# Expert tables summed on TensorE, cross attention queries in two products on one ring of two PSUM banks, and the last pair routed inside the second mixture

### Which function is being tuned?

```
x = x + self_attention(norm(x))          # layer 0
x = x + cross_attention(norm(x), ctx)    # 16 heads of 16
x = x + mixture(norm(x))                 # 8 experts, best 2, width 704, and a shared expert
x = x + linear_attention(norm(x))        # layer 1, causal, no softmax
x = x + cross_attention(norm(x), ctx)    # 16 heads of 64:
    q, k, v = x Wq, ctx Wk, ctx Wv;  softmax(q k^T / 8) v;  Wo, bo
x = x + mixture(norm(x))                 # 64 experts, best 8 out of 4 of 8 groups,
    # capacity 256 each in order of tokens, weights normalised; and a shared expert
```

### Which lines change?

It has three parts. In the first mixture the scatter of entries is gone: DVE compares each entry's row and tile number with counting rows, which gives unit vectors, and TensorE sums their products over all tokens in one PSUM bank, so that token and weight tables of all tiles lie in SBUF; two expert matrices more are loaded late. In the second cross attention queries are projected to head width first (P_AT) and then multiplied by Wk with 64 rows a head (Q_AT), nothing is folded ahead, and all small pieces share one ring over banks 6 and 7. The last pair is routed in the second mixture's block, which runs five shared units ahead and puts the pieces of the other three among the first two turns of experts; the shared weights and the turned x are loaded during the attention. Lines without a sign are unchanged; comment lines name the function.

```diff
 # packed_cross_attention
-    Q_AT = {5: 0, 6: 1, 8: 2, 10: 3, 12: 4, 13: 5, 14: 6, 17: 7}
-    V0_AT = {15: 0, 18: 1, 19: 2, 20: 3, 21: 4, 23: 5}
-    V1_AT = {0: 0, 1: 1, 2: 2, 4: 3, 5: 4, 7: 5}
+    P_AT = {5: 0, 7: 1, 11: 2, 12: 3}
+    Q_AT = {14: 0, 15: 1, 19: 2, 21: 3}
+    V0_AT = {17: (0,), 18: (1, 2), 20: (3,), 23: (4,), 25: (5,)}
+    V1_AT = {0: 0, 1: 1, 2: 2, 4: 3, 6: 4, 8: 5}
...
-        ab = Banks(k, 6, 1).plan(list(led.values()))
...
-        at_step = sorted([(n, 0, name) for n, name in own.items()] + [(n, 1, name) for name, n in routed.items()])
-        bb = Ring(k, 7, 1).plan([name for _, _, name in at_step]).ends(TURNS, Routing.PSUM)
+        order = [(X_AT, 0, "xT")] + [(n, 1, f"p{j}") for n, j in P_AT.items()]
+        order += [(n, 2, f"q{r}.{j}") for n, j in Q_AT.items() for r in range(HT)]
+        order += [(n, 3, f"v0.{m}") for n, ms in V0_AT.items() for m in ms]
+        led = [name for _, _, name in order]
+        order += [(n, 4, name) for n, name in own.items()] + [(n, 5, name) for name, n in routed.items()]
+        mr = Ring(k, 6, 2).plan([name for _, _, name in sorted(order)]).ends(TURNS, [*own.values(), *routed])
+        mr.done_in({**{name: -1 for name in led}, **{name: 1 for name in routed}})
...
-                turn(TURNS - 2, True, False, False, False, False)
...
-                def queries(j, t):
...
+                def project(j, t):
                     if j == 0:
-                        ab.wait_moved(pe, t, "xT")
-                    ab.wait_free(pe, f"q{j}", t)
-                    for r in range(2):
+                        mr.wait_moved(pe, t, "xT")
+                    mr.wait_free(pe, f"p{j}", t)
+                    for n in range(2):
                         for c in range(KC):
-                            last = pe.matmul(ab.at(f"q{j}", 128, 2, 2 * S)[:, r, :], wqk[:, c, 2 * j + r, :],
+                            last = pe.matmul(mr.at(f"p{j}", 128, 2, 2 * S)[:, n, :],
+                                             wq[:, c, (2 * j + n) * 128:(2 * j + n + 1) * 128],
                                              xT[:, c].rearrange("p u s -> p (u s)"),
                                              start=(c == 0), stop=(c == KC - 1))
-                    ab.fill_done(last, f"q{j}")
+                    mr.fill_done(last, f"p{j}")
+                def queries(j, t):
+                    mr.wait_moved(pe, t, f"p{j}")
+                    for r in range(HT):
+                        mr.wait_free(pe, f"q{r}.{j}", t)
+                    for n in range(2):
+                        for r in range(HT):
+                            rows = slice(r * A, (r + 1) * A)
+                            last = pe.matmul(mr.at(f"q{r}.{j}", 128, 2, 2 * S)[:, n, :], wkT[rows, 2 * j + n, :],
+                                             short[rows, 2 * j + n, :], start=True, stop=True)
+                            if n == 1:
+                                mr.fill_done(last, f"q{r}.{j}")
...
-                r.turn_x(pe, bb, TURNS - 1)
-                r.logits(pe, bb, TURNS - 1)
-                r.positions(pe, bb, TURNS - 1)
...
+                def move_short(j, t):
+                    mr.wait_full(act, f"p{j}", t)
+                    mr.move_done(act.activation(short[:, 2 * j:2 * j + 2], mr.at(f"p{j}", 128, 2, 2 * S), ACT.Copy,
+                                                scale=scale), f"p{j}")
                 def move_queries(j, t):
-                    ab.wait_full(act, f"q{j}", t)
-                    ab.move_done(act.activation(qT_heads[:, 2 * j:2 * j + 2], ab.at(f"q{j}", 128, 2, 2, S), ACT.Copy),
-                                 f"q{j}")
+                    for r in range(HT):
+                        mr.wait_full(act, f"q{r}.{j}", t)
+                        mr.move_done(act.activation(qT_heads[:, r, 2 * j:2 * j + 2],
+                                                    mr.at(f"q{r}.{j}", 128, 2, 2, S), ACT.Copy), f"q{r}.{j}")
...
-                for c, g in folds:
-                    folding.wait_full(act, f"w{c}{g}", 0)
-                    to = wqk[:, c].rearrange("p (t r) n -> p t r n", r=HT)[:, g // HT * 4:g // HT * 4 + 4, g % HT, :]
-                    folding.move_done(act.activation(to, folding.at(f"w{c}{g}", 128, 4, 128), ACT.Copy, scale=scale),
-                                      f"w{c}{g}")
...
 # dispatch_and_shared
-                pool.wait_ge(table_clear, 16)
-                for ch in range(2):
-                    pool.wait_ge(entries_ready, ch + 1)
-                    pool.sem_inc(passed, 1)
-                    for b in range(ch * CB, ch * CB + CB):
-                        for n in range(2):
-                            if b > 0:
-                                pool.wait_ge(d.sent[n], b * 16)
-                                pool.sem_inc(passed, 1)
-                            pool.indirect_dma_start(
-                                out=d.table, in_=entries[:, b, n, :].bitcast(I32), in_offset=None,
-                                out_offset=bass.IndirectOffsetOnAxis(ap=rows[:, b, n:n + 1].bitcast(U32), axis=0),
-                                bounds_check=d.ROOM * 128 - 1, oob_is_err=False).then_inc(d.sent[n], 16)
...
+                def sum_up(g):
+                    if g == 0:
+                        xb.wait_free(pe, "table", 0)
+                    pe.wait_ge(hot, g + 1)
+                    for n in range(2 * GB):
+                        last = pe.matmul(xb.at("table", 128, 2 * COUNT), row_hot[g % 2][:, n, :],
+                                         entry_hot[g % 2][:, n].rearrange("p v t -> p (v t)"),
+                                         start=(g == 0 and n == 0), stop=(g == B // GB - 1 and n == 2 * GB - 1))
+                    last.then_inc(summed, 1)
+                    if g == B // GB - 1:
+                        pe.wait_ge(summed, B // GB)
+                        pe.sem_inc(xb.filled[xb.bank["table"]], 1)
...
+                    link(dve.tensor_tensor(base[:], ends[:], tiles[:], ALU.subtract))
+                    link(dve.tensor_scalar(base[:], base[:], 128.0, 1.0, ALU.mult, ALU.add))
...
+                    link(dve.tensor_tensor(key[:], key[:], base[:].unsqueeze(1).broadcast_to(wide), ALU.add))
+                    link(dve.tensor_tensor(key[:], key[:], sel[:], ALU.mult))
+                    link(dve.tensor_reduce(slot[:, :, 0], key[:], AX.X, ALU.max))
+                    link(dve.tensor_reduce(slot[:, :, 1], key[:], AX.X, ALU.add))
+                    link(dve.tensor_tensor(slot[:, :, 1], slot[:, :, 1], slot[:, :, 0], ALU.subtract))
...
+                    link(dve.tensor_tensor(match, key[:].unsqueeze(2).broadcast_to(full),
+                                           slot.unsqueeze(3).broadcast_to(full), ALU.is_equal))
+                    link(dve.tensor_tensor(match, match, expd[:].unsqueeze(2).broadcast_to(full), ALU.mult))
+                    link(dve.tensor_reduce(weight, match, AX.X, ALU.add))
...
+                    link(dve.tensor_scalar(tile, slot, -64.5, 1.0 / 128, ALU.add, ALU.mult))
+                    link(dve.tensor_scalar(tile, tile, ROUNDING, None, ALU.add))
+                    link(dve.tensor_scalar(tile, tile, -ROUNDING, None, ALU.add))
+                    link(dve.tensor_scalar(row, tile, -128.0, -1.0, ALU.mult, ALU.add))
+                    link(dve.tensor_tensor(row, row, slot, ALU.add))
...
+                def unit_vectors(g):
+                    bs, n = slice(g * GB, (g + 1) * GB), 2 * GB
+                    if g >= 2:
+                        dve.wait_ge(summed, g - 1)
+                        dve.sem_inc(passed, 1)
+                    def of(values, count):
+                        return values[:, bs].rearrange("p b n -> p (b n)").unsqueeze(2).broadcast_to([S, n, count])
+                    chain.done(dve.tensor_tensor(row_hot[g % 2], row_no[:].unsqueeze(1).broadcast_to([S, n, 128]),
+                                                 of(row, 128), ALU.is_equal))
+                    link(dve.tensor_tensor(tile_hot, tile_no[:, 0:COUNT].unsqueeze(1).broadcast_to([S, n, COUNT]),
+                                           of(tile, COUNT), ALU.is_equal))
+                    for v, values in enumerate((token, weight)):
+                        link(dve.tensor_tensor(entry_hot[g % 2][:, :, v, :], tile_hot, of(values, COUNT), ALU.mult))
+                    dve.sem_inc(hot, 1)
+                def tables():
+                    xb.wait_full(dve, "table", 0)
+                    at = xb.at("table", 128, 2, COUNT)
+                    link(dve.tensor_scalar(token_f[:], at[:, 0, :], 0.0, float(NO_TOKEN), ALU.is_equal, ALU.mult))
+                    link(dve.tensor_tensor(token_f[:], token_f[:], at[:, 0, :], ALU.add))
+                    link(dve.tensor_scalar(d.token[:], token_f[:], -1.0, None, ALU.add))
+                    xb.move_done(dve.tensor_copy(d.weight[:], at[:, 1, :]), "table")
...
 # tiled_experts, GpSimd
-                def gather(t, v, copies, loads):
```

(113 more changed lines are left out.)

340 lines of the change are left out of this document (171 added, 169 removed).

### What does the profiler show before the change?

One profiled execution on the slowest core, in us unless ns is written; L12 is line 12 of the kernel. 1 busy time (PEld: TensorE's weight loads), 2 busy tenths in 40 slices (PEclk: granted clock), 3 DMA queues, 4 the chain that ended last, 5 costly groups with the idle time before them and its releaser, 6 DMA issues. The chain is left out here.

```text
span 3730.9 us, 76847 instructions
## 1 busy us (share of the span) xinstructions
PE 3302.3 (89%) x24490; PEld 2470.5 (66%) x24491; DVE 1864.8 (50%) x5115; ACT 1651.2 (44%) x4558; POOL 847.8 (23%) x920
## 2 busy tenths in 40 slices
PE   5999997899999794699997979999999999959882
PEld 4777775666666562477775767777777777646761
DVE  3555564677777651122223644565656656542333
ACT  2555554666666420122221326666565665521220
POOL 0000000000000024333332110123233232331774
PEclk9999998999999897899998989999999999979996
DMA  8400002100000151111112010100000000022884
GB/s 275 118 0 0 0 0 103 44 10 8 10 10 10 40 148 39 22 31 30 30 26 52 0 40 7 31 27 22 15 11 15 9 14 12 9 90 83 214 208 132
DMA packets 152370, 181.53 MB, mean 49 GB/s; under 512 B 46428, under 2 KB 126425, under 8 KB 151276
## 3 DMA queue, kind: packets, MB, share of 16 engines
q1 hardware_dynamic: 98578, 133.38, 12.0%
q0 software_dynamic: 47808, 26.74, 4.5%
q10 hardware_dynamic: 5914, 20.52, 1.6%
HBM read 116.17 MB, written 103.88 MB: 59 GB/s over the span
## 5 line engine op out<-in xcount | busy, mean ns | idle before, releaser
L1203 DVE TENSOR_REDUCE e_nmx<-PS 128x1 f32<-128x361 f32 x416 | 221.1, 532 | 405.4 <-PE PS L1044 387.7
L1556 ACT ACTIVATE b_p<-PS,b_nmx 100x361 f32<-100x361 f32 x512 | 275.5, 569 | 163.0 <-DVE b_nmx L1643 163.0
L847 POOL DMA_INDIRECT slot_rows<-r_row,r_rows_now x256 | 256.8, 1003 | 399.7 <-DVE e_p L1210 315.6
L1044 PE MATMUL PS<-e_cT,e_qT 128*128 128x361 f32 x832 | 330.1, 479 | 0.0
L1150 ACT ACTIVATE e_pT<-PS 121x384 f32<-121x384 f32 (+1 forms) x416 | 199.2, 479 | 226.1 <-PE PS L1051 222.0
L1643 DVE TENSOR_REDUCE b_nmx<-PS 100x1 f32<-100x361 f32 x512 | 247.5, 526 | 90.9 <-PE PS L1404 89.0
L2519 PE MATMUL PS<-c_wgu,c_tile_xT 128*128 x912 | 290.7, 462 | 1.3 <-ACT c_tile_xT L2574 1.3
L1051 PEld LDWEIGHTS PS<-ident,e_p 128*121 128x121 f32 x1248 | 199.7, 186 | 96.6 <-issue 1.1
L1155 ACT ACTIVATE e_p<-PS,e_nmx 128x361 f32<-128x361 f32 x416 | 232.7, 559 | 69.3 <-DVE e_nmx L1203 67.4
L2767 POOL DMA_INDIRECT sum<-f_y,f_y_token x128 | 198.8, 1553 | 132.1 <-issue 114.4
L1411 PE MATMUL PS<-ident,b_p 100*121 100x100 f32 x1536 | 222.1, 281 | 6.7 <-PEq L181 4.2
(11 more groups left out here) (325 smaller groups left out, 6476.4 us busy)
## 6 DMA issues: line engine op xcount, KB each, us to landing
f_w<-in_f_W SPq DMA_DIRECT2D x64, 384.0 KB
slot_rows<-a_empty SPq DMA_DIRECT2D x1, 21504.0 KB, 65.0
f_xg<-slot_rows SPq DMA_DIRECT2D x64, 336.0 KB
c_wgu<-in_c_GU ACTq DMA_DIRECT2D x8, 1408.0 KB, 16.8
sum<-X SPq DMA_DIRECT2D x2, 3200.0 KB, 56.8
f_sums<-sum SPq DMA_DIRECT2D x16, 400.0 KB
b_cT<-in_ctx_T SPq DMA_DIRECT2D x32, 181.5 KB, 2.3
e_cT<-in_ctx_T SPq DMA_DIRECT2D x32, 181.5 KB, 2.4
```

Source lines behind the costliest of these rows:

```text
L847: pool.indirect_dma_start(out=self.rows, in_=self.row[:, u, :], in_offset=None, out_offset=bass.IndirectOffsetOnAxis(ap=self.rows_now[:, u ...
L1044: sr.fill_done(pe.matmul(sr.at(f"s{m}", ROWS, CTX), qT[:, at:at + ROWS], cT[:, u, 0:CTX], start=True, stop=True), f"s{m}")
L1203: dve.tensor_reduce(nmx[:, m:m + 1], sr.at(f"s{m}", ROWS, CTX), AX.X, ALU.max, negate=True).then_inc(max_ready, 1)
L1556: sr.move_done(act.activation(p[:, g % 2, a, 0:CTX], sr.at(f"s{g}{a}", S, CTX), ACT.Exp, bias=nmx[:, g, a:a + 1]), f"s{g}{a}")
```

### What were the times without the change?

| what | value |
|---|---|
| median time (3 runs) | 3722.03 us (3721.7 to 3722.63) |
| profiled execution, time / span | 3732.61 us / 3730.9 us |
| TensorE busy | 3302.3 us, 89% |
| DVE / ACT / GpSimd busy | 1864.8 / 1651.2 / 847.8 us |
| mean granted TensorE clock | 0.954 of full speed |

### Faster or slower?

The edit saved 2.5% of the run time.

The changed kernel took 3628.39 us (median of 4 runs, 3624.79 to 3632.43) beside 3722.33 us for the kernel before (4 runs, 3721.7 to 3727.42): a ratio of 0.9749, with a 95% interval of 0.9734 to 0.9763. That is 94 us less. Its profiled execution took 3628.8 us, with a span of 3627.0 us; the mean granted TensorE clock rose from 0.954 to 0.967.

The account below looks back on a forecast made before the run. The prediction took TensorE to bound most of the program, with the change acting at two handoffs where it idles and one stage where it does not: 3722 - 50 - 28 - 26 = 3618 us, range 3580 to 3652.

Parts of the forecast that it names:

- the table: First mixture, wait before the first expert tile: about 30 us of 81.3 us idle time left, a gain of 50.
- The attention: Second cross attention: 32 us over the turns less some 11 us less preparation counted with it, stage gain 28.
- the mixture: Second mixture: five shared units fill TensorE's wait, experts start about 52 us earlier, some 26 given back, gain 26.
- about 18 us more on TensorE: First mixture: TensorE's adding up of DVE's unit vectors, sized by the durations of like operations.
- some 10 us until the first gather lands: First mixture: the wait left after TensorE's sums, before the first expert tile.
- three shared units squeezed into two expert turns overfill TensorE: Second mixture, first expert turns: this gives back some 26 us of the 52 us earlier start.
- room in the turns: Second mixture: expert turns go at GpSimd's pace, with TensorE busy 12.56 of 16 us.
- query products 3 us a turn cheaper: Second cross attention: half stay full at 6.1 us, paired ones take 3 instead, from 12.2 a turn; 49 in all.
- waits of 1.2 us for the addition of y0 and 0.8 for the place counts: Second cross attention, shared ring: these costs a turn cut the saving of 49 us to 32 in all.
- 11 less preparation: Second cross attention, ahead of its turns: some 11 us less preparation.
- The strongest way to slower: Ring's waits take about 2.4 us each, 115 less 49 saved; second-mixture scatters no earlier; only table's 50 counts: 3738 us; slower 0.02.

### Why was the prediction right in its outcome, and where its terms were off?

The forecast was 3618 us with a range of 3580 to 3652, faster; 3628.4 was measured. The outcome was right, and so was the table as the largest part. The attention was forecast as the second part and came out as the smallest: that term was mis-sized. That the sum came so near is luck in part. The forecast added up to 104 us and the two profiles are 103.9 apart, but the table gave 57.4 of them where 50 stood and the mixture 29.4 where 26 stood, the attention 14.5 where 28 stood, and 2.4 came from a stretch that the forecast left out, the expert tiles of the first mixture and the linear attention.

**The main cause is the table of the first mixture.** Before, TensorE stood idle for 81.30 us ahead of its first expert tile while GpSimd finished sending 64 small transfers to a table in DRAM, one waiting for another. With the sums on TensorE that idle time is 7.54 us and the tile starts 57.4 us earlier. With the scatter put back alone the kernel took 3699.6 us against 3630.1, 70 us more: it is more than half of what the whole change gives. The forecast said 50. It counted about 18 us more on TensorE and some 10 us until the first gather lands, and both were in fact a little less: eight sums of 1.94 us each, 15.5 in all, and the 7.54 us. The row of the timeline of the kernel after, one sum behind matmuls of the shared expert:

```profile
1450.66 1.94 PE L2262 MATMUL PS<-c_wd 100*128 100x114 f32 x16
```

**The second mixture gained about what was forecast, by the mechanism that was named.** The forecast was that experts start 52 us earlier and that 26 come back, since three shared units squeezed into two expert turns overfill TensorE. The profiles have 48.9 and 19.5, a net of 29 where 26 stood; with the old second mixture put back alone the kernel took 3665.8 us, 36 more. Of what comes back, 26 was too high: counted from the first expert to the end the kernel before took 308.9 us and the one with the old mixture 311.2, the changed one 328.4 and, run again, 323.2, so 12 to 20 come back. The overfill shows where it was placed, in the first two turns: behind the first expert the 32nd of GpSimd's 128 transfers starts after 69.9 us in the kernel before and after 85.7 in the changed one, 15.8 later, and the 64th is 15.9 later. One premise was off: the forecast took TensorE to have room in the turns (12.56 of 16 us busy), but in the first ones it was full before as well (16.00 of 16), for some 48 us, and now for some 108.

The earlier start of the experts has two sources. With the old mixture put back TensorE's first shared product came 31.9 us behind the last addition of y, after waits of 7.96 us for the routing and 16.46 for the turned x; in the changed kernel it comes after 0.5. And five units ahead instead of eight save only some 15 us more, as the five take 66.4 us with the routing among them where the eight took 81.9. With seven units ahead instead of five the kernel took 3639.4 us, 9 more: experts started 20.8 us later, and by the medians about half of that came back. So the units hidden among the experts are cheaper there than ahead of them, but not free.

**The attention is the term that was mis-sized.** The forecast was a gain of 28 us: query products 3 us a turn cheaper, waits of 1.2 us for the addition of y0 and 0.8 for the place counts, so 1.0 a turn and 17 over the turns, and 11 less preparation. Measured were 7.1 us in the preparation and next to nothing in the turns: a steady turn took 65.8 us before and 65.7 after, and with the old attention put back alone the kernel took 3635.2 us, only 5 more than the changed one.

The two waits came as forecast: 18.3 us in 15 turns (1.22 each) and 11.3 in 14 (0.81 each). A third, for values of the turn before, adds 0.26. The kernel before had 0.64 us of such waits in a turn, which went, so TensorE's idle time rose by 1.65 us a turn where 2.0 were forecast.

The step that failed is the saving of 3 us a turn on the query products. The forecast halved the listed durations, 12.2 us a turn, and took pairs of 64 rows at half price, from attention scores 100 columns wide that cost 0.060 us against 0.122 for full products of equal width. But listed durations overlap: from start to start the old queries occupied 10.83 us a turn (eight groups of 1.35). And the paired queries, 200 columns wide, take 0.88 us for eight where full ones take 1.36, 0.65 of the price and not half. The half price did not hold at 100 columns either, in the same rows read from start to start. The timeline of the kernel before, in its first self-attention:

```profile
302.72 0.51 PE L409 MATMUL PS<-ident,a_sm 100*100 100x100 f32 x4
303.06 3.60 PE L385 MATMUL PS<-a_wv,a_xT 128*100 128x512 f32 x8
...
307.43 0.95 PE L399 MATMUL PS<-a_kT,a_qT 64*100 64x100 f32 x16
308.31 1.96 PE L385 MATMUL PS<-a_wv,a_xT 128*100 128x512 f32 x4
```

Four full ones (L409, 100 rows against the identity) occupy 0.34 us, 0.085 each, and sixteen paired ones 0.88, 0.055 each: 0.65 again. The listed 0.51 of a group of four holds 0.17 us of overlap with what comes next, the listed 0.95 of a group of sixteen only 0.07, and that made the full ones look twice as dear.

Now four full groups occupy 5.44 and four paired ones 3.51, 8.95 in all: 1.88 less. On top of it the score products behind each of the four paired groups occupy 0.71 us instead of 0.60, 0.44 a turn. By the busy time TensorE was relieved of about 1.6 us a turn (65.08 before, 63.45 after) instead of 3, and the waits took all of that.

That the wait for y0 stands in series is shown: with DVE's addition moved ahead of the reduction beside it the wait was gone, a steady turn took 64.45 us instead of 65.73, and the kernel 3611.1 us, 19 less.

The Trainium skill, page "TensorEngine Tiling (Array Packing)", section "Theoretical Speedup", gives up to 2x for a dimension of at most 64. From start to start this case's traces show 1.5 at both widths (0.085 / 0.055 at 100 columns, 1.36 / 0.88 at 200). The same page, section "Key Properties", says that a change of the tiling mode drains TensorE; the trace agrees in so far as score products of 128 rows take 0.71 us behind paired ones and 0.60 behind full ones. That a drain is what takes the 0.11 us is not shown.

**The preparation gained 7.1 us, not 11** (5 to 10 by the other profiles). The folding, 7.84 us on TensorE, is gone, but it was also what ran while the clock came up: the granted clock was 0.60 during the folding and 1.00 at the first query products, which took 1.59 us for eight. Now the first ones come right behind 16.07 us without a matmul, at a granted clock of 0.50 (1.2 GHz, where 1.00 is 2.4), and take 3.00 us. The four groups ahead of the first turn took 10.44 us in all, where 1.59 to 1.62 each at a clock of 1.00 make 6.4: some 4 us more, an estimate from these rows, and about what the preparation fell short by. The timeline and, below it, windows of the kernel before:

```profile
2219.26 7.84 PE L1112 MATMUL PS<-e_wkT,e_wqT 64*128 64x128 f32 x64 [14.25 <-DMA e_bo<-in_e_bo]
...
2229.16 1.59 PE L1020 MATMUL PS<-e_xT,e_wqk 128*128 128x200 f32 x8 [0.69 <-ACT e_xT L1133]
```

```profile
2219.00:2227.00 8.00, 7.74 (x64) 7.65 (x64) 1.17 (x5) 3.94 (x7) 0.70 (x1) 0.60 0.01 2
2229.00:2233.00 4.00, 3.21 (x16) 2.62 (x16) 0.25 (x1) 0.52 (x2) 0.00 (x0) 1.00 0.00 0
```

The same stretch in the kernel after:

```profile
2162.00:2170.00 8.00, 6.19 (x17) 4.99 (x16) 0.74 (x2) 1.50 (x3) 0.28 (x1) 0.50 0.00 0
```

**What was set against it did not come.** The strongest way to slower priced each of the ring's waits at a whole step, about 2.4 us. The waits were 1.22, 0.81 and 0.26 us: TensorE lost about half a step at most. It also let the second mixture's transfers on GpSimd start no earlier than before, but the first came 76.8 us behind the last addition of y instead of 123.2.

**What stays open.** The stretches of the two profiles differ by 103.9 us and the medians by 94; which stretch holds the 10 us by which the profiled execution before was above its median isn't known. The undone parts add up to 111 us, but kernels with the scatter differ between comparisons by up to 17 us, so the table's 70 is sure to some 15 only; its rank is not in doubt. With the scatter back its 64 transfers took 162.4 us from the first to the last, in the kernel before 154.3; why is not known. The four runs with the old second mixture lay between 3653.6 and 3672.3 us, so its 36 is sure to some 10.

### What carries over to other kernels?

Serial small transfers through DRAM, each waiting for the one before, are worth replacing by dense arithmetic even when the arithmetic is wasteful: 15.5 us of sums on TensorE took away 74 us of its idle time. When two rings of PSUM buffers become one, list for each engine what it does between a buffer's fill and its release: here one addition in the wrong place of DVE's order cost 1.2 us a turn, and moving it gave 19 us for no other change. A price is read from start to start, since listed durations overlap (10.83 us of queries a turn, not 12.2), and the overlap weighs more on short groups: pairs of 64 rows that seemed to cost half by listed durations cost 0.65 of the full price from start to start, at 100 columns as at 200.

### What did the runs show of the hardware that was not expected?

- Pairs of 64-row products, from start to start: 0.055 us against 0.085 for a full one at 100 columns (groups of 16 and of 4), and 0.88 us against 1.36 for a group of eight at 200 columns, and 0.11 us more for the two score products behind each of the latter. What keeps them from half price was not tried.
- The clock at a stage's start: after 16.07 us without a matmul the first products ran at a granted clock of 0.50 and took 3.00 us instead of 1.59. Taking out work ahead of a stage also takes out what brought the clock up for it.
- The kernel before stood at 3722, 3733 and 3739 us in three comparisons, the changed one at 3628 and 3630. Chained through DRAM, a transfer of the scatter took 2.4 to 2.6 us from the start of one to the next on average (154.3 and 162.4 us for 64 in two profiles), of which GpSimd was busy 1.0.
- Behind the window in which the second mixture's DMA share is 0.95, ScalarE and DVE each stand idle with no release that the profile can name, 7.96 and 4.13 us, and TensorE has 2.25 of 8 us of work. The timeline of the kernel after, ScalarE and DVE:

```profile
3255.17 0.50 ACT L2948 ACTIVATE f_s_gated<-PS 128x400 f32<-128x400 f32 x1 [7.96 <-remote]
...
3258.13 0.57 DVE L2992 TENSOR_TENSOR f_s_h<-f_s_gated,PS 128x400 f32<-128x400 f32 x1 [4.13 <-remote]
```

  The cause was not tried and is left open.
